# Grouping the half-height products of four experts, with four down accumulators

## What was changed

The half-height products of four experts are issued together, after every fourth expert, in place of two experts' after every second; the last four experts keep groups of two. Each full chunk is issued alone, one expert after its `gate_up`. For that the down accumulators take four banks, the third and fourth of which come from the turned rows (two banks to one) and from the shared units (two banks to one between unit 10 and the last 14). Hidden rows have three buffers in place of two, gathered rows nine in place of eight, and weight pairs still three, loaded two at a time.

```diff
-GX = 8
+GX = 9
-        hidT = sb("hidT", [P, 2, 3, P])
+        hidT = sb("hidT", [P, 3, 3, P])
-        GT, GU, DN = bank[5:7], (bank[0], bank[7]), (bank[4], bank[3])
+        GT, GU, DN = bank[5], (bank[0], bank[7]), (bank[4], bank[3], bank[6], bank[2])
+        def bank_of(u):
+            return 0 if EARLY <= u < total_units - LATE else seq[u][1] % 2
+        def middles(e):
+            if 0 < e < E - 3 and e % 4 == 0:
+                return range(e - 4, e)
+            return range(E - 4, E - 2) if e == E - 2 else ()
...
-                    if e % 2 and e // 2 - 1 >= UP2:
-                        sp.wait_ge(dn_done, 2 * (e // 2 - 1 - UP2) + 2)
-                        load_down(e // 2 - 1)
+                    if e - U >= 4 and (e - U) % 4 < 2:
+                        q = (e - U) // 4 * 2 + 1 + (e - U) % 4
+                        sp.wait_ge(dn_done, 2 * (q - UP2) + 2)
+                        load_down(q)
...
-                def down_first(q):
...
-                def down_rest(q):
...
+                def down_full(e):
+                    v, q = e % 2, e // 2
+                    if v == 0:
+                        pe.wait_ge(dn_in[q % UP2], 16 * (q // UP2 + 1))
+                    pe.wait_ge(hid_ready, e + 1)
+                    if e >= 4:
+                        pe.wait_ge(y_ready, e - 3)
+                    elif e == 3:
+                        pe.wait_ge(shid_ready, (EARLY - 2 * SC) // 2 + SC)
+                    nc.tensor.matmul(DN[e % 4][:], hidT[:, q % 3, 2 * v, :], dn_w[:, q % UP2, 2 * v, :], start=True, stop=False)
+                def down_middles(experts):
                     for h in range(2):
-                        for v in range(2):
-                            last = nc.tensor.matmul(DN[v][:, h * HALF:(h + 1) * HALF],
-                                                    hidT[v * REST:(v + 1) * REST, q % 2, 1, :],
+                        for e in experts:
+                            v, q = e % 2, e // 2
+                            last = nc.tensor.matmul(DN[e % 4][:, h * HALF:(h + 1) * HALF],
+                                                    hidT[v * REST:(v + 1) * REST, q % 3, 1, :],
                                                     dn_w[v * REST:(v + 1) * REST, q % UP2, 1, h * HALF:(h + 1) * HALF],
                                                     start=False, stop=(h == 1))
...
-                    if e >= 2:
-                        (down_rest if e % 2 else down_first)(e // 2 - 1)
-                down_first(PAIRS - 1)
-                down_rest(PAIRS - 1)
+                    if e:
+                        down_full(e - 1)
+                    if middles(e):
+                        down_middles(middles(e))
+                down_full(E - 1)
+                down_middles(range(E - 2, E))
...
-                    if e % 2 and e >= 3:
-                        scaled(e - 3)
-                        scaled(e - 2)
+                    for d in middles(e):
+                        scaled(d)
```

More of the change, by code:

```diff
@@ L299, in first_unit @@
             return EARLY + min(e if e < 3 else 3 + (e - 3) * (total_units - EARLY - LATE - 3) // (E - U - 4), total_units - EARLY - LATE)
+        def bank_of(u):
+            return 0 if EARLY <= u < total_units - LATE else seq[u][1] % 2
         def bank_before(u):
-            mine = [v for v in range(u) if seq[v][1] % 2 == seq[u][1] % 2]
+            mine = [v for v in range(u) if bank_of(v) == bank_of(u)]
             return seq[mine[-1]] if mine else None
+        def middles(e):
+            if 0 < e < E - 3 and e % 4 == 0:
+                return range(e - 4, e)
+            return range(E - 4, E - 2) if e == E - 2 else ()
         sums = [a["out"], nc.dram_tensor("odd_sum", (T, D), F32, kind="Internal").ap()]
@@ L718, in bank_free @@
                     before = bank_before(u)
+                    if bank_of(u) and u - 2 < total_units - LATE <= u:
+                        pe.wait_ge(y_ready, E)
                     if before is None:
@@ L732, in half_up @@
                     for c in chunks:
-                        last = nc.tensor.matmul(UP[g][:], k.upT[:, c, g * SI + s * P:g * SI + (s + 1) * P],
+                        last = nc.tensor.matmul(UP[bank_of(u)][:], k.upT[:, c, g * SI + s * P:g * SI + (s + 1) * P],
                                                 xnT[:, c, b * N:(b + 1) * N], start=(c == 0), stop=(c == KC - 1))
@@ L750, in shared_down @@
                     for s in range(SC):
-                        last = nc.tensor.matmul(UP[t % 2][:], shid[b % 2][:, s, t * P:(t + 1) * P], k.downT[:, s, :],
+                        last = nc.tensor.matmul(UP[bank_of(u)][:], shid[b % 2][:, s, t * P:(t + 1) * P], k.downT[:, s, :],
                                                 start=(s == 0), stop=(s == SC - 1))
@@ L849, in transposes @@
                     pe.wait_ge(g_in[e % GX], 16 * (e // GX + 1))
-                    if e >= 2:
-                        pe.wait_ge(gxT_ready, e - 1)
+                    if e:
+                        pe.wait_ge(gxT_ready, e)
                     for c in range(KC):
-                        last = nc.tensor.transpose(GT[e % 2][:, c * P:(c + 1) * P], gx[:, e % GX, c * P:(c + 1) * P], k.ident[:])
+                        last = nc.tensor.transpose(GT[:, c * P:(c + 1) * P], gx[:, e % GX, c * P:(c + 1) * P], k.ident[:])
                     last.then_inc(gT_done, 1)
@@ L1081, in gx_copy @@
                         act.wait_ge(gu_done, e - 1)
-                    nc.scalar.activation(gxT[:, e % 2, :, :].rearrange("p c q -> p (c q)"), GT[e % 2][:],
+                    nc.scalar.activation(gxT[:, e % 2, :, :].rearrange("p c q -> p (c q)"), GT[:],
                                          ACT.Copy).then_inc(gxT_ready, 1)
@@ L1255, in shared_up @@
                         dve.wait_ge(sums_clear, 16 * NT)
-                    nc.vector.tensor_tensor(shid[b % 2][:, s, :], UP[1][:], sg[:, m % 2, :], ALU.mult).then_inc(shid_ready, 1)
+                    nc.vector.tensor_tensor(shid[b % 2][:, s, :], UP[bank_of(seq.index((b, 2 * s + 1)))][:], sg[:, m % 2, :], ALU.mult).then_inc(shid_ready, 1)
                 def shared_down(t):
@@ L1261, in shared_down @@
                         dve.wait_ge(total_ready, t + 1)
-                    nc.vector.tensor_tensor(k.x[:, t, :], UP[t % 2][:], k.x[:, t, :], ALU.add).then_inc(x3_ready, 1)
+                    nc.vector.tensor_tensor(k.x[:, t, :], UP[bank_of(seq.index((t // TB, 2 * SC + t % TB)))][:], k.x[:, t, :], ALU.add).then_inc(x3_ready, 1)
                 for c in range(KC):
@@ L1369, in hidden @@
                     dve.wait_ge(eg_ready, e + 1)
-                    if q >= 2:
-                        dve.wait_ge(dn_done, 2 * (q - 1))
+                    if q >= 3:
+                        dve.wait_ge(dn_done, 2 * (q - 2))
                     for i in range(3):
                         g, u, h = place_of(i), place_of(3 + i), place_of(3 * v + i)
-                        last = nc.vector.tensor_tensor(hidT[h[1], q % 2, h[0], :], GU[v][u[1], u[0] * P:(u[0] + 1) * P],
+                        last = nc.vector.tensor_tensor(hidT[h[1], q % 3, h[0], :], GU[v][u[1], u[0] * P:(u[0] + 1) * P],
                                                        eg[g[1], g[0] * P:(g[0] + 1) * P], ALU.mult)
@@ L1382, in scaled @@
                         dve.wait_ge(added[lane(e - YB)], 16 * (earlier(e - YB) + 1))
-                    nc.vector.tensor_scalar(y[:, e % YB, :], DN[e % 2][:], gx[:, e % GX, D + e:D + e + 1], None,
+                    nc.vector.tensor_scalar(y[:, e % YB, :], DN[e % 4][:], gx[:, e % GX, D + e:D + e + 1], None,
                                             ALU.mult).then_inc(y_ready, 1)
```

## The program it belongs to

```python
x = x + xattn(ctx_512, _layernorm(x), ...)            # two layers, 4 graphs of 512 nodes
E, K, CAP, H, I, SI = 64, 6, 128, 512, 192, 384        # per expert: 128 slots
# _moe, called once on all 2048 rows of _layernorm(x):
gx = xp[buf_tok]                                       # gather: [E, CAP, H]
gu = jnp.einsum('ech,ehi->eci', gx, gate_up_proj)      # H=512 -> 2*192
g, u = jnp.split(gu, 2, axis=-1)
hid = jax.nn.silu(g) * u
eo = jnp.einsum('eci,eih->ech', hid, down_proj) * buf_w[..., None]   # 192 -> 512
routed = zeros.at[buf_tok.reshape(-1)].add(eo.reshape(-1, h))[:T]
shared = silu(xf @ shared_gate_w.T) * (xf @ shared_up_w.T) @ shared_down_w.T
out = x + routed + shared
```

## Where the time went without the edit

| what | value |
|---|---|
| time, median of 3 runs | 554.48 us (551.6 to 555.18) |
| profiled execution, its own time | 555.53 us |
| its span in the trace | 552.4 us |
| granted TensorE clock, mean | 0.995 |
| TensorE busy | 529.5 us, 96% of the span |
| VectorE, ScalarE, GpSimd busy | 259.1, 167.5, 226.0 us |
| bytes moved | 155.15 MB, mean 281 GB/s |

### Profiler output for the unedited kernel

The page is one execution under the profiler, slowest core; times in us unless marked ns, Lnnn a source line. Parts: engine busy times, 40 slices in busy tenths (PEclk is TensorE's granted clock), DMA queues, the critical chain, the costliest instruction groups (busy, mean ns, idle before and its releaser), DMA issues.

```text
span 552.4 us, 8212 instructions
## 1 busy us (share of the span) xinstructions
PE 529.5 (96%) x3015; PEld 353.2 (64%) x3015; DVE 259.1 (47%) x681; ACT 167.5 (30%) x344; POOL 226.0 (41%) x221
## 2 busy tenths in 40 slices
PE   6899999899999999999999999999999999999975
PEld 3445544445466877877778777787777777864422
DVE  1876779999912333332323232233332332335751
ACT  4766697775121211211212121211121121200000
POOL 4052154664070544544445354444545544442000
PEclk9999999999999999999999999999999999999989
DMA  8956377779374999999999999999999999938972
GB/s 290 374 202 231 105 255 236 297 235 413 116 205 146 301 346 350 317 326 344 292 347 308 309 365 308 344 301 342 324 320 350 330 310 360 202 43 232 386 291 80
DMA packets 53996, 155.15 MB, mean 281 GB/s; under 512 B 7296, under 2 KB 8832, under 8 KB 52416
## 3 DMA queue, kind: packets, MB, share of 16 engines
q1 hardware_dynamic: 34192, 109.47, 53.2%
q0 software_dynamic: 16320, 40.39, 30.8%
q10 hardware_dynamic: 3440, 4.72, 2.4%
HBM read 116.28 MB, written 38.28 MB: 280 GB/s over the span
## 4 chain that ended last, share of the span: by engine, by line
PE 62%; DMA 14%; DVE 13%; issue 5%; SPq 2%; ACT 2%; POOL 1%; POOLq 0%; DVEq 0%; ACTq 0%
PE bank L864 27%; DMA out<-y,table 7%; PE bank L751 5%; PE bank L884 5%; PE bank L853 5%; PE bank L733 5%; PE bank L881 4%; PE bank L874 4%; PE bank L639 4%; DMA raw_down<-in_sh_down 3%; DMA gu_w<-out 2%; DVE x L1151 2%; DVE bn L1154 2%; DVE ones_hi L1216 2%; DMA odd_sum<-y,table 1%
## 5 line engine op out<-in xcount | busy, mean ns | idle before, releaser
L864 PE MATMUL bank<-gxT,gu_w 128*128 128x128 f32 x1536 | 182.0, 275 | 0.0
L864 PEld LDWEIGHTS bank<-gxT,gu_w 128*128 128x128 f32 x1536 | 176.6, 192 | 0.5 <-issue 0.5
L1374 DVE TENSOR_TENSOR hidT<-bank,eg 64x128 f32<-64x128 f32 x192 | 55.7, 290 | 184.6 <-ACT eg L1092 182.9
L562 POOL DMA_INDIRECT out<-y,table x33 | 52.2, 1581 | 151.8 <-DVE y L1383 138.7
L733 PE MATMUL bank<-xnT,upT 128*128 128x512 f32 x192 | 88.6, 599 | 2.6 <-DVE shid L1256 1.8
L1082 ACT ACTIVATE gxT<-bank 128x512 f32<-128x512 f32 x64 | 38.2, 597 | 131.5 <-PE bank L853 131.5
L568 POOL DMA_INDIRECT gx<-rows_dram,table x64 | 63.1, 986 | 27.2 <-issue 18.6
L1092 ACT ACTIVATE eg<-bank 128x256 f32<-128x256 f32 x64 | 24.6, 384 | 134.3 <-PE bank L864 134.3
L1383 DVE TENSOR_SCALAR y<-bank,gx 128x512 f32<-128x512 f32 x64 | 45.1, 746 | 30.7 <-PE bank L884 30.7
L733 PEld LDWEIGHTS bank<-xnT,upT 128*128 128x128 f32 x192 | 34.1, 190 | 39.2 <-issue 32.7
L639 PE MATMUL bank<-w,h1T 128*128 128x512 f32 x128 | 57.7, 593 | 0.0
(11 more groups left out here) (176 smaller groups left out, 456.1 us busy)
## 6 DMA issues: line engine op xcount, KB each, us to landing
gu_w<-in_gate_up SPq DMA_DIRECT2D x64, 768.0 KB, 7.8
dn_w<-in_down SPq DMA_DIRECT2D x32, 768.0 KB, 7.9
x<-in_x SPq DMA_DIRECT2D x4, 1024.0 KB, 14.3
feat_dram<-feat SPq DMA_DIRECT2D x16, 256.0 KB, 3.4
out<-shid SPq DMA_DIRECT2D x8, 512.0 KB, 3.8
odd_sum<-shid SPq DMA_DIRECT2D x8, 512.0 KB, 4.4
rows_dram<-rows ACTq DMA_DIRECT2D x4, 1024.0 KB, 9.4
gu_w<-out SPq DMA_DIRECT2D x4, 1024.0 KB, 9.5
```

The costliest lines, as they stand in the source:

```text
L562: pool.indirect_dma_start(sums[lane(e)], bass.IndirectOffsetOnAxis(ap=table[:, e:e + 1], axis=0), y[:, e % YB, :], None, compute_op=ALU.ad ...
L864: last = nc.tensor.matmul(GU[e % 2][:, m * P:(m + 1) * P], gu_w[:, e % U, c, m * P:(m + 1) * P], gxT[:, e % 2, c, :], start=(c == 0), stop ...
L1374: last = nc.vector.tensor_tensor(hidT[h[1], q % 2, h[0], :], GU[v][u[1], u[0] * P:(u[0] + 1) * P], eg[g[1], g[0] * P:(g[0] + 1) * P], ALU. ...
```

## Forecast, written ahead of the run

The prediction took TensorE as the bound of the expert stage, with transfers nearly as tight. Saving 4.5 us and giving back 0.7 us made 3.8 of 554.5 us: forecast 550.7 us, range 546.5 to 555.5.

## Timing with the edit

Change in run time: -1.1%.

The changed kernel takes 547.28 us (543.88 to 549.1, 6 runs) against 553.58 us before. The ratio is 0.9886 with a 95% interval of 0.9852 to 0.992: about 6.3 us less, with 4.4 to 8.2 us inside the interval. The profiled execution took 549.1 us, its span is 545.8 us, 6.6 us shorter than the span before.

What follows compares the result with a forecast made beforehand.

Steps and rivals of the forecast that it cites:

- What bounds the stage: Expert stage: TensorE sets the pace, busy for a whole 40 us stretch; transfers nearly as tight, share 1.04.
- one bank each for the turned rows and the shared units costs nothing: Accumulator banks: one for turned rows and one for shared units cost nothing, as their readers finish an expert earlier.
- The price of a group: Expert stage, TensorE: each half-height group costs 0.3 us beyond 0.86 us of streaming; 15 fewer groups save 4.5 us.
- The loss at the last expert: Last expert: hidden rows take 1.5 us, only one full chunk of 0.86 us covers that; about 0.7 us lost once.
- Down weights arriving late, the way to slower: Expert stage: bursts of four on nearly full transfers; 1 us waits in some 14 groups give about 564 us.
- The merging stage moving with TensorE: Kernel end: the scatter chain keeps its length, so the merging stage should move with TensorE.
- The likeliest class: Whole kernel: time within 1% of before, chance 0.59; faster by over 1% 0.27, slower by over 1% 0.14.

## Review

### Why the prediction was right, and where its sum was off

The cause of the outcome is the number of turns of TensorE between full-height and half-height products: 32 visits to the half-height form became 17. The experts' stage, from their first gate and up product to the first of the last 14 shared units, fell from 339.73 to 334.32 us. With the groups put back to two experts, and banks, buffers and order of loads left as changed, it took 339.58 us. So the grouping is 5.26 of the 6.6 us between the two traces.

- **What bounds the stage.** The prediction took TensorE as the bound, with transfers nearly as tight. The bound held: TensorE stays busy for all of the 40 us stretches from 200 to 480 us, and no product there waits for a load. How near the transfers come to setting the pace was not tested; their share read 1.03 between 320 and 360 us. That one bank each for the turned rows and the shared units costs nothing held as well: no product of the stage waits for one.
- **The price of a group.** Predicted: 0.3 us for each of 15, 4.5 us in all, with the rest of a group streaming in pairs. The runs with one, two and four experts to a group confirm that reading: four instructions on one half take 1.05 us up to the next work, eight on both halves 1.06 us. With the same products on all 128 rows the price is gone: sixteen take 3.45 us, 16 x 0.215. The Trainium skill says in "TensorEngine Tiling (Array Packing)", section Key Properties, that a change of tiling mode drains the engine. The traces fit that, with about 0.10 us ahead of a group and 0.20 us behind it in every grouping that was run. The size was a little low: it is 0.35 us, 5.26 us for 15. The traces give 0.33 us of it: sixteen instructions in one group take 0.28 us less than in two, and the transposes behind a half-height group take 0.49 us up to the next product, behind a full product 0.44 us. The term left out the transposes.
- **The loss at the last expert.** Predicted: 0.7 us given back, as one full chunk no longer covers the hidden rows. This step failed, in its sign. TensorE does wait there now, for 0.55 us. But before, it waited 0.93 us at the end of the same stage for VectorE to empty an accumulator, and with four accumulators that wait is gone, with groups of two as well. The net of the two waits is 0.38 us gained; the stage with all of the change but the grouping was 0.15 us shorter than before. The prediction counted the new wait and did not look for the one that it replaced.
- **Down weights arriving late, the way to slower.** It did not come. Pairs of down weights land at 11.1 us at the median in place of 7.9, and TensorE never waited for one. The 14 us that the prediction gave each pair before its use were not the same for all: of the two pairs that one group sets free, the first is issued 11.4 to 14.9 us ahead of the product that reads it, the second 17 to 21 us. The tightest left 2.8 us: issued at 457.36, landed 8.6 us later, read at 468.78. The later landing does not need groups of four: with groups of two and the rest of the change the median is 10.7 us.
- **The merging stage moving with TensorE.** About so: from the first of the last 14 shared units to the end it took 53.77 us, before the change 54.65. With groups of two it took 52.4 us, with groups of one 53.4 us, and with full-height products 50.0 us. Of the 0.9 us, 0.7 us are shorter waits of TensorE for VectorE's shared products (3.3 us in place of 4.0); why they are shorter stays open.

The sum was 3.8 us and the forecast 550.7 us. The measured gain is 6.3 us (4.4 to 8.2), and the time of 547.28 us lies in the stated range, 0.8 us from its fast end. The likeliest class, within 1%, was missed narrowly: the ratio is 0.9886, with an interval that reaches 0.992. In the trace, 5.4 us of the gain are the experts, 1.6 us more than the sum: 0.76 us in the price of the groups, and 0.85 us because the rest of the change gave 0.15 us where 0.7 us of loss were booked. The kernel with all of the change but the grouping was 1.9 us (0.5 to 3.4) faster than before; where those come from stays open.

### What to carry to other kernels

Count how often TensorE turns between products of full and half height, not only how much it computes: here each visit cost about 0.35 us, whether it held four, eight or sixteen instructions. Collect the half-height products of several steps into one visit, and pay for it in accumulators and buffers that can be spared (here the changed banks and buffers cost the stage nothing), as long as the loads that are released later still have slack. When a change adds a wait at some place, look in the trace for the wait that it takes away at the same place before booking the loss.

### What the runs showed of the hardware that was not expected

The last 24 instructions of TensorE are the same in all five programs, yet took 12.26 us before and 10.57 us with the full-height products. Timeline and stretches (us, busy by engine, clock, DMA share, GB/s) of the kernel before, then the same of the one with full-height products:

```profile
533.49 12.26 PE L751 MATMUL bank<-downT,shid 128*128 128x512 f32 x24 [2.62 <-DVE shid L1256]
```

```profile
497.00:533.00 36.00, 32.49 (x84) 13.78 (x82) 25.65 (x30) 1.79 (x3) 3.73 (x3) 1.00 0.97 329
533.00:538.00 5.00, 4.51 (x7) 1.99 (x8) 0.43 (x1) 0.00 (x0) 0.00 (x0) 0.66 0.35 146
538.00:546.00 8.00, 7.75 (x19) 3.10 (x17) 2.29 (x4) 0.00 (x0) 0.00 (x0) 1.00 0.26 98
```

```profile
547.02 10.57 PE L765 MATMUL bank<-downT,shid 128*128 128x512 f32 x24 [1.30 <-DVE shid L1273]
```

```profile
546.00:551.00 5.00, 3.98 (x10) 1.83 (x11) 1.66 (x3) 0.00 (x0) 0.00 (x0) 1.00 0.62 262
```

The granted clock read 1.00 (2.4 GHz) up to 533 us, through nearly all of the idle time of 2.62 us ahead of them. It read 0.66 in the 5 us from there, a mixture of both levels (1.2 and 2.4 GHz), with 0.50 from 533.6 to 536.9, and 1.00 again behind that. After an idle time of 1.30 us in the other run it stayed at 1.00. The other three programs idled 2.97 us (the changed kernel), 2.42 us (groups of two) and 2.42 us (groups of one) there, their clock fell too, and the instructions took 12.27, 12.13 and 12.26 us. No run changed the idle time alone, so that it is the cause of the fall is not shown. The fall cost 12.26 - 10.57 = 1.7 us at the very end of the path, before the change as after it, so it is no part of the gain. The wait is for VectorE's shared product, which stands behind the merging adds in its queue: before, the last add starts at 530.54 and the shared product at 532.75.
